# A recommender kernel: SyncE fetches one field of the odd tiles row by row, and table pieces go ahead of spreading copies in the prologue

### Which function is being tuned?

```python
emb = tables[jnp.arange(F)[None, :], sparse]
Lz = jnp.einsum('bfe,dfe->bd', emb, Wz) + bz
inner = jnp.einsum('bie,bje->bij', emb, emb)
Lp_inner = jnp.einsum('bij,dij->bd', inner, Wpi) + bpi
s = emb.sum(axis=1)
outer = s[:, :, None] * s[:, None, :]
Lp_outer = jnp.einsum('bij,dij->bd', outer, Wpo) + bpo
L1 = Lz + Lp_inner + Lp_outer + B1
deep_x = jnp.concatenate([L1, dense], axis=1)
h = jnp.tanh(deep_x @ W1 + b1)
h = jnp.tanh(h @ W2 + b2)
out = (h @ W3 + b3)[:, 0]
```

### What does the change do?

One gathered field (slot 29) of every odd tile is no longer gathered by GpSimd. SyncE reads its row numbers into registers, 16 at a time, and issues one DMA of 256 bytes for each of the 128 samples. These are placed around the store of the sums and the rotated loads: of tile 1's rows, 80 before the first store and 48 behind it; in the loop, 64 for each tile, 4 between store and loads and 60 behind the loads. VectorE computes the row numbers of this field on one partition. GpSimd is left with 472 gathers. In the prologue the pieces of the hot tables are split in another order relative to the spreading copies, one exact look-up moves ahead of the third transposes, and in the first step the pairs are formed behind the masks and two partial sums.

The diff, cut to its core; the helpers that it also adds to ScalarE's block are not called.

```diff
+SP_SLOT = 29
+SP_LOAD = 16
+SP_SEMS = 4
...
-    COLD = [[c for c in range(j * CQ, (j + 1) * CQ) if c not in HOT] for j in range(NQ)]
+    BY_SP = [(), (SP_SLOT,)]
+    COLD = [[[c for c in range(j * CQ, (j + 1) * CQ) if c not in HOT and c not in BY_SP[b]] for j in range(NQ)]
+            for b in range(2)]
...
-        dense_y = sb("dense_y", [F + 1, B])
+        dense_y = sb("dense_y", [P, B])
...
+        SPN = NT // 2 * P
+        sp_raw = dense_y[2 * F:2 * F + 1, 0:SPN].bitcast(I32)
+        sp_from_end = dense_y[2 * F:2 * F + 1, SPN:2 * SPN]
+        sp_row = sp_raw.rearrange("p (u n) -> p u n", n=P)
...
             sp.dma_start(raw[:, F:], sparse_t[:, 2 * F:]).then_inc(raw_rest_loaded, DMA_INC)
+            sp.dma_start(sp_raw, sparse_sp).then_inc(sp_raw_loaded, DMA_INC)
             sp.dma_start(id_sb[:], ident).then_inc(id_loaded, DMA_INC)
...
-            def rotate_sums(t):
+            def fetch_rows(u, lo, hi):
+                for k in range(lo, hi, SP_LOAD):
+                    n = min(SP_LOAD, hi - k)
+                    _, row = nc.values_load_multi_w_load_instructions(
+                        sp_row[0:1, bass.ds(u, 1), k:k + n].rearrange("p a n -> p (a n)"),
+                        engines=[mybir.EngineType.SP], min_val=0, max_val=F * V - 1,
+                        skip_runtime_bounds_check_because="DVE bounds every row number to its field's rows")
+                    for i in range(n):
+                        sp.dma_start(emb[k + i:k + i + 1, 1, SP_SLOT, :],
+                                     rows[bass.ds(row[i], 1), :]).then_inc(
+                                         sp_gathered[(k + i) * SP_SEMS // P], DMA_INC)
+
+            def store_sums(t):
                 sp.wait_ge(s_ready, t + 1)
                 sp.dma_start(s_dram, s_twice[:]).then_inc(s_stored, DMA_INC)
+
+            def load_rotated(t):
                 sp.wait_ge(s_stored, (t + 1) * DMA_INC)
-                if isinstance(t, int) and t == 0:
-                    sp.wait_ge(wpo_summed, SUM_STEPS)
                 for h in range(2):
                     chunks = NR - h
                     src = bass.AP(tensor=s_dram.tensor, offset=h * TB,
                                   ap=[[TB, E], [2 * TB, chunks], [1, TB]])
                     sp.dma_start(s_rot[h * E:(h + 1) * E, 0:chunks, :], src).then_inc(rot_loaded, DMA_INC)
 
-            rotate_sums(0)
-            with sp.Fori(1, NT - 1) as t:
-                rotate_sums(t)
+            sp.wait_ge(sp_rows_step, 4)
+            fetch_rows(0, 0, 80)
+            store_sums(0)
+            fetch_rows(0, 80, P)
+            sp.wait_ge(sp_rows_step, 8)
+            sp.wait_ge(wpo_summed, SUM_STEPS)
+            load_rotated(0)
+            with sp.Fori(1, NT // 2) as u:
+                sp.wait_ge(transposed, quarter(u * 2 - 1, NQ - 1))
+                for w in range(2):
+                    store_sums(u * 2 - 1 + w)
+                    fetch_rows(u, w * HB, w * HB + 4)
+                    load_rotated(u * 2 - 1 + w)
+                    fetch_rows(u, w * HB + 4, (w + 1) * HB)
...
-                    for c in COLD[j]:
+                    for c in COLD[parity][j]:
...
-                pe.wait_ge(gathered[parity][j], use * len(COLD[j]) * DMA_INC)
+                pe.wait_ge(gathered[parity][j], use * len(COLD[parity][j]) * DMA_INC)
+                if any(c // CQ == j for c in BY_SP[parity]):
+                    for fetched in sp_gathered:
+                        pe.wait_ge(fetched, use * (P // SP_SEMS) * DMA_INC)
...
             fetch_exact(1, 0)
+            fetch_exact(1, 1)
             transposes(0, 0, 1, 2)
-            fetch_exact(1, 1)
             transposes(0, 0, 1, 3)
...
+            def number_sp_rows(lo, hi, done):
+                dve.wait_ge(sp_raw_loaded, DMA_INC)
+                nc.vector.tensor_scalar(sp_from_end[:, lo:hi], sp_raw[:, lo:hi], 0.0, float(V),
+                                        ALU.is_lt, ALU.mult).then_inc(sp_rows_step, 1)
+                dve.wait_ge(sp_rows_step, done + 1)
+                nc.vector.tensor_scalar(sp_from_end[:, lo:hi], sp_from_end[:, lo:hi],
+                                        float((SP_SLOT % 2 * FH + SP_SLOT // 2) * V), None,
+                                        ALU.add).then_inc(sp_rows_step, 1)
+                nc.vector.tensor_scalar(sp_raw[:, lo:hi], sp_raw[:, lo:hi], float(-V), float(V - 1),
+                                        ALU.max, ALU.min).then_inc(sp_rows_step, 1)
+                dve.wait_ge(sp_rows_step, done + 3)
+                nc.vector.tensor_tensor(sp_raw[:, lo:hi], sp_raw[:, lo:hi], sp_from_end[:, lo:hi],
+                                        ALU.add).then_inc(sp_rows_step, 1)
...
                 quarter_in(t, parity, 1)
-                if first:
-                    form_pairs(b)
                 if not last:
                     mark_hot(t + 1)
                 quarter_sum(t, parity, 0)
                 quarter_sum(t, parity, 1)
+                if first:
+                    form_pairs(b)
...
+            number_sp_rows(0, P, 0)
             divide_hot()
             next_quotients(0)
             mark_hot(0)
             next_quotients(1)
             mark_hot(1)
+            number_sp_rows(P, SPN, 4)
             take_high(0)
             take_high(1)
-            split_pieces(2, 4)
+            split_pieces(2, C1)
             quarter_in(0, 0, 0)
             pick_hot(0, 0, 0)
-            split_pieces(4, C1)
+            take_mid(C1 - 2)
+            take_mid(C1 - 1)
             quarter_sum(0, 0, 0)
             quarter_in(0, 0, 1)
             pick_hot(0, 0, 1)
-            split_pieces(C1, 10)
+            take_high(C1)
+            take_high(C1 + 1)
             quarter_sum(0, 0, 1)
+            split_pieces(C1 + 2, 11)
+            pick_hot(1, 1, 0)
+            split_pieces(11, PIECES)
             quarter_in(0, 0, 2)
-            pick_hot(1, 1, 0)
-            split_pieces(10, 13)
+            take_mid(PIECES - 2)
+            take_mid(PIECES - 1)
             quarter_in(0, 0, 3)
             pick_hot(1, 1, 1)
             quarter_sum(0, 0, 2)
             quarter_sum(0, 0, 3)
-            split_pieces(13, PIECES)
-            take_mid(PIECES - 2)
-            take_mid(PIECES - 1)
...
             piece_to_psum(1)
-            split_pieces(2, 4)
+            split_pieces(2, C1)
             spread_quarter(0, 0, 0)
-            split_pieces(4, C1)
+            mid_part(C1 - 2)
+            mid_part(C1 - 1)
+            high_parts(1)
             spread_quarter(0, 0, 1)
-            high_parts(1)
-            split_pieces(C1, 10)
-            spread_quarter(0, 0, 2)
-            split_pieces(10, 13)
-            spread_quarter(0, 0, 3)
-            split_pieces(13, PIECES)
+            piece_to_psum(C1)
+            piece_to_psum(C1 + 1)
+            split_pieces(C1 + 2, PIECES)
             mid_part(PIECES - 2)
             mid_part(PIECES - 1)
+            spread_quarter(0, 0, 2)
+            spread_quarter(0, 0, 3)
...
+    sparse_sp = a["sparse"].reshape(B // P, P, F)[1::2, :, SP_SLOT % 2 * (F // 2) + SP_SLOT // 2].reshape(1, -1)
+
```

More of the change, by code:

```diff
@@ L17, with build_rec @@
 ROUND = float(3 << 22)
-def build_rec(nc, sparse_t, dense_t, tables, wz_t, wpi_t, wpo_a, wpo_b, w1, w2, w3,
+SP_SLOT = 29
+SP_LOAD = 16
+SP_SEMS = 4
+def build_rec(nc, sparse_t, sparse_sp, dense_t, tables, wz_t, wpi_t, wpo_a, wpo_b, w1, w2, w3,
               bias_cols, b3, ident, stack, hot_t, quot_no, rest_no, out):
@@ L159, in build_rec @@
         rows_ready = sem("rows_ready")
+        sp_raw_loaded = sem("sp_raw_loaded")
+        sp_rows_step = sem("sp_rows_step")
+        sp_gathered = [sem(f"sp_gathered{i}") for i in range(SP_SEMS)]
         bias_step = sem("bias_step")
@@ L798, in bias_upper_l1, with store_sums, load_rotated @@
                                      bias=l1_bias[:, 1:2]).then_inc(upper_l1_ready, 1)
+            def bias_upper_l1():
+                act.wait_ge(l1_turned, NT)
+                nc.scalar.activation(l1[:, 1, :], s_bank[:, 1, :], ACT.Identity,
+                                     bias=l1_bias[:, 1:2]).then_inc(upper_l1_ready, 1)
+            def store_sums(t):
+                act.wait_ge(s_ready, t + 1)
+                act.dma_start(s_dram, s_twice[:]).then_inc(s_stored, DMA_INC)
+            def load_rotated(t):
+                act.wait_ge(s_stored, (t + 1) * DMA_INC)
+                for h in range(2):
+                    chunks = NR - h
+                    src = bass.AP(tensor=s_dram.tensor, offset=h * TB,
+                                  ap=[[TB, E], [2 * TB, chunks], [1, TB]])
+                    act.dma_start(s_rot[h * E:(h + 1) * E, 0:chunks, :], src).then_inc(rot_loaded, DMA_INC)
             def tanh1(t):
@@ L919 @@
     arrays = {
-        "sparse_t": sparse, "dense_t": a["dense"].T, "tables": a["tables"], "wz_t": wz, "wpi_t": wpi,
+        "sparse_t": sparse, "sparse_sp": sparse_sp, "dense_t": a["dense"].T, "tables": a["tables"], "wz_t": wz, "wpi_t": wpi,
```

### Where does the old version spend its time?

One profiled execution on the slowest core, in us unless ns is written; L12 is line 12 of the kernel. 1 busy time (PEld: TensorE's weight loads), 2 busy tenths in 40 slices (PEclk: granted clock), 3 DMA queues, 4 the chain that ended last, 5 costly groups with the idle time before them and its releaser, 6 DMA issues.

```text
span 643.0 us, 10544 instructions
## 1 busy us (share of the span) xinstructions
PE 601.3 (94%) x3684; PEld 458.7 (71%) x3684; DVE 390.6 (61%) x905; ACT 350.5 (55%) x889; POOL 453.4 (71%) x484
## 2 busy tenths in 40 slices
PE   1983679999999999999999999999999999999997
PEld 1433558778786877878786877868786877868875
DVE  6467755748475665748475665747565665847370
ACT  0676715637464645737464554737464564736661
POOL 6777777777777777777777777777777777777300
PEclk9985899999999999999999999999999999999999
DMA  8963463636373643737373553636373543637230
GB/s 262 402 144 32 50 72 36 89 31 95 27 97 27 86 39 37 87 26 98 26 98 27 61 64 31 93 26 97 26 98 27 68 56 31 95 27 99 16 73 2
DMA packets 54682, 46.24 MB, mean 72 GB/s; under 512 B 9443, under 2 KB 46195, under 8 KB 53875
## 3 DMA queue, kind: packets, MB, share of 16 engines
q0 software_dynamic: 15360, 15.76, 29.0%
q1 hardware_dynamic: 39300, 30.21, 21.6%
HBM read 44.87 MB, written 1.06 MB: 71 GB/s over the span
## 4 chain that ended last, share of the span: by engine, by line
PE 86%; ACT 4%; DVE 4%; DMA 3%; issue 2%; SPq 1%; DVEq 0%
PE ps_l L324 19%; PE ps_g L358 17%; PE ps_l L304 16%; PE ps_g L297 10%; PE ps_l L312 8%; PE ps_t L275 4%; PE ps_mlp L383 3%; DMA hot_raw<-hot_t 2%; PE ps_mlp L380 2%; ACT gram L489 2%; ACT xg L750 2%; DMA rot_pairs<-s_scratch 1%; PE s_bank L282 1%; PE ps_g L350 1%; PE ps_mlp L390 1%
## 5 line engine op out<-in xcount | busy, mean ns | idle before, releaser
L260 POOL DMA_INDIRECT emb<-tables,base_and_raw x480 | 453.2, 944 | 149.3 <-issue 144.8
L750 ACT COPY xg<-linT 64x256 f32<-64x256 f32 x256 | 162.6, 635 | 148.4 <-DVE linT L612 145.4
L489 DVE COPY gram<-ps_g 32x64 f32<-32x64 f32 x512 | 136.5, 267 | 43.2 <-PE ps_g L297 36.6
L489 ACT COPY gram<-ps_g 32x64 f32<-32x64 f32 x512 | 137.7, 269 | 31.9 <-PE ps_g L297 26.2
L304 PE MATMUL ps_l<-wz_sb,linT 128*128 128x256 f32 x512 | 127.0, 392 | 0.0
L324 PE MATMUL ps_l<-wpo_sb,rot_pairs 128*128 128x256 f32 (+1 forms) x544 | 123.2, 382 | 0.0
L358 PE MATMUL ps_g<-hot_tab,one_hot 128*128 128x448 bf16 x588 | 115.8, 352 | 3.5 <-DVE one_hot L590 3.5
L324 PEld LDWEIGHTS ps_l<-wpo_sb,rot_pairs 128*128 128x128 f32 (+1 forms) x544 | 100.8, 190 | 17.8 <-issue 5.3
L304 PEld LDWEIGHTS ps_l<-wz_sb,linT 128*128 128x128 f32 x512 | 94.2, 194 | 16.2 <-issue 3.6
L358 PEld LDWEIGHTS ps_g<-hot_tab,one_hot 128*128 128x128 bf16 x588 | 57.5, 98 | 54.5 <-DVE one_hot L590 3.9
L616 DVE TENSOR_REDUCE s_part<-xg 128x64 f32<-128x512 f32 x64 | 43.5, 681 | 56.8 <-ACT xg L750 56.8
(11 more groups left out here) (79 smaller groups left out, 325.1 us busy)
## 6 DMA issues: line engine op xcount, KB each, us to landing
rot_pairs<-s_scratch SPq DMA_DIRECT2D x15, 544.0 KB
emb<-tables,base_and_raw POOLq DMA_INDIRECT x480, 3.3
rot_pairs<-s_scratch SPq DMA_DIRECT2D x15, 512.0 KB
hot_raw<-hot_t SPq DMA_DIRECT2D x2, 1568.0 KB, 10.5
wpo_sb<-wpo_a SPq DMA_DIRECT2D x1, 2176.0 KB, 25.4
rot_pairs<-wpo_b SPq DMA_DIRECT2D x1, 2176.0 KB, 30.9
wz_sb<-wz_t SPq DMA_DIRECT2D x1, 2048.0 KB, 17.6
wpi_sb<-wpi_t SPq DMA_DIRECT2D x1, 1024.0 KB, 20.2
```

The source lines that it names most:

```text
L260: nc.gpsimd.indirect_dma_start(out=emb[:, parity, c, :], out_offset=None, in_=rows, in_offset=bass.IndirectOffsetOnAxis(ap=row_of[:, t * F ...
L489: last = copy(dst, src)
L750: last = nc.scalar.copy(xg[g * E:(g + 1) * E, parity, :, f0:f0 + KQ], src.rearrange("p k b -> p b k"))
```

### How long did it take before?

| | us |
|---|---|
| Time, median of 3 | 643.99 |
| The profiled execution's own time | 644.85 |
| Its span | 643.0 |
| TensorE busy | 601.3 |
| GpSimd busy, 480 gathers of 0.94 us | 453.4 |
| VectorE busy / ScalarE busy | 390.6 / 350.5 |
| TensorE busy from 94 us to 613 us | all of it, at full granted clock |
| Period of a tile (store of the sums, 325.55 us to 361.98 us) | 36.43 |
| SyncE in one tile: store, wait for it, issue of two loads (325.55 us to 329.78 us) | 4.2 |
| Last transposes start on TensorE | 607.07 |
| TensorE waits in the prologue: first sums / mirror sums / masks | 10.6 / 5.0 / 3.5 |

### What was expected?

TensorE was taken to bound the steady state, with GpSimd just as close; 9.5 us of prologue gain, less 0.5 us and 1 us for delay, gave about 8 us net: 636.0 us, range 632.0 to 643.0.

### Faster or slower?

New time over old: 1.1365, so slower.

The changed kernel took 733.85 us (median of 4, 731.61 to 735.70) against 644.38 us for the kernel before, run beside it: a ratio of 1.1365 (95% interval 1.134 to 1.1391), 89 us slower.

A forecast was written before the change was run, and what follows sets the result against it.

The forecast's parts named there:

- TensorE bounds the steady state and GpSimd runs just as close, so a gain in the prologue needs fewer gathers.: Steady state: TensorE busy 94 to 613 us, GpSimd's 480 gathers unbroken; eight fewer free 10 us, just enough.
- The prologue gives 9.5 us, less 0.5.: Prologue: first sums about 6 us earlier, 3.5 us mask wait removed; 0.5 us lost to row numbers and a load.
- A row costs about 0.4 us.: SyncE's one-row copies: smallest copy takes 0.34 us to issue; with registers estimated at 0.4 us.
- 64 rows at 0.4 us and 4.5 us for store and loads lie inside the 36.43 us of a tile.: SyncE in the loop: 64 copies take 26 us per tile, plus 4.5 us, fitting within the tile's 36.43 us.
- In the prologue the 128 rows end near 74 us, with about 1 us of delay.: SyncE in the prologue: 51 us of copies from 22 us on; rotated sums about when first pairs need them.
- The way to the other side: 0.6 us a row, SyncE becomes the pacer, 725 us.: SyncE needs 43 us per tile, pacing 14 tiles, ending near 725 us; chance of slower by over 0.2%: 0.24.

### Why was the prediction wrong?

The prediction was 636.0 us, in a range of 632 to 643; the kernel took 733.85 us against 644.38 us. **The main cause is where SyncE's one-row copies stand against TensorE's deadline.** One gathered field of each odd tile came by 128 copies of one row each, issued by SyncE. Half of an odd tile's 128 rows come behind the store of the even tile's sums. That store cannot go before TensorE has made the sums, and TensorE asks for the last row 27.5 us later. With two rotated loads and 64 rows behind the store they land only after 35.8 us. TensorE waits 8 to 10 us in each of the 7 odd tiles after tile 1, 62.4 us together, and runs slower behind each wait. With 24 rows moved ahead of the first store of each pair of tiles, and the number of copies unchanged, the waits for rows went to none and the kernel took 667.38 us.

Point by point:

- *TensorE bounds the steady state and GpSimd runs just as close, so a gain in the prologue needs fewer gathers.* Right. With the new prologue order and all 480 gathers on GpSimd the kernel took 644.43 us beside 645.79 for the kernel before, with 5.4 us of TensorE's waits for gathers in 6 places of the loop; with 473 gathers and no row copies (the field left out of the later odd tiles), 638.31 us.
- *The prologue gives 9.5 us, less 0.5.* The mechanism was right, its size somewhat too large. Without row copies the gain was 7.5 us in all. In that run the sums of the first tile came 3.1 us earlier, not 6: ScalarE's spreading copies of the third and fourth quarter now follow all table pieces, 5.15 us in one stretch, and these sums wait for both. TensorE's wait of 3.5 us for the one-hot masks of tile 2 went, as predicted.
- *A row costs about 0.4 us.* Too low: 60 rows in the loop took 28.70 us, 0.48 each, and the 80 in the prologue 42.88 us, 0.54 each; there six of the issues between 26 and 33 us took 0.59 to 1.28 us instead of 0.23. The copies alone were near the guess, 0.41 us from one start to the next; the load of 16 registers between batches, up to 1.3 us, was not counted apart.
- *64 rows at 0.4 us and 4.5 us for store and loads lie inside the 36.43 us of a tile.* **This is the step that failed.** It held the work against the period of a tile. The same sum at the measured 0.48 us gives 35.2 us and still fits, so the price of a row alone is not the loss. The copies have a start, the store behind TensorE's sums, and a deadline, the fourth transposes, only 27.5 us apart; the remaining 9 us of the period do not help: SyncE idles there, 11.9 us in each pair of tiles, before a store whose sums are not ready. Even at 0.4 us a row, 60 rows (24 us), the 5.8 us from the store to the first of them and 1.3 us from the last issue to the transposes make 31 us, which is over 27.5. That price itself was not tried.
- *In the prologue the 128 rows end near 74 us, with about 1 us of delay.* They ended at 91.65 us. The first rotated loads stood behind them and were issued at 91.76 us. VectorE waited 20.6 us for them before it could form the pairs, and its copy that frees the bank for the fourth transposes of tile 1 stood behind the pairs: TensorE waited 17.1 us. Here too a short list of copies on the deadline stood behind a long one without it.
- *The way to the other side: 0.6 us a row, SyncE becomes the pacer, 725 us.* The time was near by luck, the mechanism was not this one: a row cost 0.48 us, and SyncE still idled 13.3 us of each pair of tiles of 84.0 us. It became a pacer in one half of each pair only.

The Trainium skill, Perfetto Trace Analysis, § What "DMA-bound" means, names the issuing sequencer as one of the things that a DMA-bound kernel can be bound on, where its track is solid with DMA slices that show descriptor generation and not data movement. The trace agrees for the half of each pair in which TensorE waits: 60 rows of 256 bytes, 15 KB, held SyncE for 28.70 us. The page DMA: Bandwidth & Descriptors of the Trainium skill, § Issuing engines are not separate DMA queues, calls the time to initiate a DMA usually small beside the DMA itself. For a list of one-row copies this trace shows otherwise: the 60 took 28.70 us to issue, and TensorE started 1.3 us after the last issue.

With 24 rows ahead of the store and tile 1's field back on GpSimd, four runs lay between 643.8 and 658.2 us. SyncE's work for two tiles fills nearly all of the 72.9 us that two tiles took before, so rows put ahead of a store delay the rotated sums: in one tile the store went 3.9 us after its sums were ready. These had hardly any slack before the change; in some tiles of the kernel before, VectorE already waited for them, as in this one:

```profile
337.92 2.29 DVE L632 TENSOR_TENSOR rot_pairs<-rot_pairs,s_bank 128x2048 f32<-128x2048 f32 x1 [0.45 <-DMA rot_pairs<-s_scratch]
```

In the profiled execution with 24 rows ahead and tile 1's field on GpSimd, one of the longer ones, TensorE waited 11.0 us for masks behind these pairs and was busy for 3.7 us more than in the run without row copies; together that is 14.7 of the 15.8 us between their spans. Whether some split of the rows gives a gain over the kernel before was not tried.

### What carries over to other kernels?

When work moves to an idle engine, compare it not with the period of the loop but with the time between the event that releases it and the moment its result is asked for; on an engine that works in program order, the wait of one instruction delays all that stands behind it. Put the work that nothing holds back into the wait, and keep the transfers that others wait for ahead of long lists of small copies. Price a copy with its registers: here the register loads raised it from 0.41 to 0.48 us.

### What did the runs show of the hardware?

- A copy of one row of 256 bytes with its row number from a register took SyncE 0.23 us to issue and 0.41 us from one start to the next; a load of 16 registers from SBUF took up to 1.3 us, one of 4 registers 0.49 us.
- GpSimd's gather brought 128 rows for 1.25 us of GpSimd's time, less than 3 rows cost on SyncE at 0.48 us.
- After waits of 8 to 10 us TensorE ran at the lower of its two levels for a while: four transposes in 1.11 us instead of 0.60, a granted clock of 0.50 from 442 to 444 us, and a mean of 0.88 in the stretches from 183 to 226 us and from 269 to 312 us, against 1.00 before the change.
